# Turning q and x1 by DMA transposes instead of TensorE transposes

**Trace summary.** One profiled execution on the slowest core, in us unless ns is written; L12 is line 12 of the kernel. 1 busy time (PEld: TensorE's weight loads), 2 busy tenths in 40 slices (PEclk: granted clock), 3 DMA queues, 4 the chain that ended last, 5 costly groups with the idle time before them and its releaser, 6 DMA issues.

```text
span 2940.8 us, 49799 instructions; the slowest of 8 cores (2928.3 to 2940.8 us)
## 1 busy us (share of the span) xinstructions
PE 2891.7 (98%) x18008; PEld 1699.2 (58%) x18008; DVE 2107.6 (72%) x2665; ACT 902.5 (31%) x1531; POOL 497.5 (17%) x442
## 2 busy tenths in 40 slices
PE   8999999999999999999999999999999999999998
PEld 3444444444454444456888888888854444444443
DVE  7867698889877777765766666665567767676773
ACT  4444200113343343245444334433311111111112
POOL 0001133331121111121111111111121212121210
PEclk9999999999999999999999999999999999999999
DMA  6577633364343333336445434442643333333331
GB/s 193 181 231 226 205 111 119 112 198 135 94 136 94 101 114 105 91 112 218 147 152 164 157 135 142 157 150 102 221 165 114 144 116 143 124 134 123 135 129 43
DMA packets 176367, 417.17 MB, mean 142 GB/s; under 512 B 13488, under 2 KB 95424, under 8 KB 166144
## 3 DMA queue, kind: packets, MB, share of 16 engines
q1 hardware_dynamic: 135936, 266.38, 28.3%
q0 software_dynamic: 40192, 147.61, 14.4%
HBM read 270.29 MB, written 143.66 MB: 141 GB/s over the span
## 4 chain that ended last, share of the span: by engine, by line
PE 89%; DVE 4%; DMA 3%; issue 2%; ACT 1%; DVEq 0%; SPq 0%; ACTq 0%; POOL 0%; POOLq 0%
PE p L1057 13%; PE p L1059 13%; PE p L1102 13%; PE p L1103 13%; PE p L830 7%; PE p L833 7%; PE p L832 7%; PE p L999 2%; PE p L1004 2%; PE p L1003 2%; PE p L1000 2%; PE p L1001 2%; PE p L1002 2%; DMA gsl<-w2r 1%; DMA gsl<-w1r 1%
## 5 line engine op out<-in xcount | busy, mean ns | idle before, releaser
L1057 PE MATMUL p<-boph,w1s 128*128 128x256 bf16 x3584 | 782.9, 273 | 0.7 <-DVE st L2081 0.5
L1059 PE MATMUL p<-bopl,w1s 128*128 128x256 f16 x3584 | 782.9, 273 | 0.0
L1057 PEld LDWEIGHTS p<-boph,w1s 128*128 128x128 fp8e4 x3584 | 350.7, 98 | 42.7 <-issue 1.9
L1059 PEld LDWEIGHTS p<-bopl,w1s 128*128 128x128 fp8e4 x3584 | 350.6, 98 | 40.5
L1102 PE MATMUL p<-w2b,fS 128*128 128x512 fp8e4 x768 | 292.7, 381 | 4.1 <-DVE rb L2232 4.1
L1103 PE MATMUL p<-w2b,lS 128*128 128x512 fp8e4 x768 | 292.6, 381 | 0.0
L1102 PE MATMUL p<-w2b,fA 128*128 128x512 fp8e4 x512 | 194.0, 379 | 0.0
L1103 PE MATMUL p<-w2b,lA 128*128 128x512 fp8e4 x512 | 194.0, 379 | 0.0
L2088 DVE TENSOR_TENSOR lA<-fA 128x2048 f16<-128x2048 f32 x48 | 139.8, 2912 | 63.0 <-DMA fA<-hd 63.0
L2088 DVE TENSOR_TENSOR lS<-fS 128x2048 f16<-128x2048 f32 x64 | 169.5, 2649 | 5.1 <-DVE fS L2102 0.5
L833 PE MATMUL p<-wqT_,xlo 128*128 128x512 bf16 x448 | 170.1, 380 | 0.0
(11 more groups left out here) (332 smaller groups left out, 5811.9 us busy)
## 6 DMA issues: line engine op xcount, KB each, us to landing
hd<-st POOLq DMA_DIRECT2D x128, 512.0 KB, 5.8
fA<-hd SPq DMA_DIRECT2D x64, 1024.0 KB, 6.8
gsl<-w1r SPq DMA_DIRECT2D x32, 512.0 KB, 4.9
gsl<-w2r SPq DMA_DIRECT2D x32, 512.0 KB, 5.3
wsl<-w1r SPq DMA_DIRECT2D x32, 512.0 KB, 3.9
xt<-xtm SPq DMA_DIRECT2D x32, 512.0 KB, 3.6
x1bd<-x POOLq DMA_DIRECT2D x32, 512.0 KB, 3.0
x1td<-x1T POOLq DMA_DIRECT2D x32, 512.0 KB, 4.3
```

Source lines behind the costliest of these rows:

```text
L1057: e.matmul(bank[:, 0:256], w1s[:, j, i, c, :], boph[g % 2][:, i, c, :], start=(not adds and c == 0), stop=False, skip_group_check=adds)
L1059: last = e.matmul(bank[:, 0:256], w1s[:, j, i, c, :], bopl[g % 2][:, i, c, :], start=False, stop=(c == 3), skip_group_check=adds)
```

**Starting point.**

- median time (3 runs): 2942.4 us (2940.55 to 3276.63)
- profiled execution, its time: 2942.53 us
- its span, slowest core: 2940.8 us (cores 2928.3 to 2940.8)
- TensorE busy: 2891.7 us (98%)
- VectorE busy: 2107.6 us (72%)
- ScalarE busy: 902.5 us (31%)
- granted TensorE clock: 0.996 to 0.997 on every core
- HBM read, written: 270.29 MB, 143.66 MB

**Task.**

```python
# x: (16, 2048, 1024), 16 heads of 64
q, k, v = proj(Wq, bq), proj(Wk, bk), proj(Wv, bv)
q_kern, k_kern = exp(q - max(q)), exp(k - max(k))
kv = einsum('bhsd,bhse->bhde', k_kern, v)
denom = einsum('bhqd,bhd->bhq', q_kern, k_kern.sum(2)) + 1e-06
y = einsum('bhqd,bhde->bhqe', q_kern, kv) / denom[..., None]
x = layernorm(x + y @ Wo.T + bo)                  # x1 below
h = relu(x @ quantize(W1).T + b1)                 # ternary weights, d_ff = 4096
x = layernorm(x + h @ quantize(W2).T + b2)
```

**Patch.** q is normalised, split into a high and a low bf16 part as it lies in SBUF (ACT `q_hi`, DVE `q_lo`), and each part is turned by a DMA transpose that SP issues. x1 is not turned any more, and `x1td` is gone: the quarters are loaded from `x1bd` with tokens on partitions, sums are formed there, and each of the seven operands is split into `xth` and `xtl`, two slots each, and turned by two DMA transposes into `boph` and `bopl`. For the next group one operand is formed every two steps. The TensorE transposes, the PSUM copies behind them and their waits go; the order of ScalarE, VectorE and SP around them is changed accordingly.

```diff
+        def turn_q(n, r):
+            hi, lo = q_parts(n, r)
+            if n:
+                e.wait_ge(t_o, 2 * (n - 1) + r + 1)
+            e.wait_ge(s_qh, 2 * n + r + 1)
+            e.dma_start_transpose(out=qTh[r][:], in_=hi[:]).then_inc(d_qt[r], 16)
+            e.wait_ge(v_ql, 2 * n + r + 1)
+            e.dma_start_transpose(out=qTl[r][:], in_=lo[:]).then_inc(d_qt[r], 16)
...
-                e.dma_start(out=xq[i][:], in_=x1td[g, :, 4 * dh:4 * dh + 4, 256 * th:256 * th + 256]
+                t = 4 * g + 2 * th
+                e.dma_start(out=xq[i][:], in_=x1bd[t:t + 2, :, 512 * dh:512 * dh + 512].rearrange("s p d -> p s d")
                             ).then_inc(d_xq[i], 16)
+        def turn_x(g, i):
+            k, b, _ = operand(g, i)
+            if g >= 2:
+                e.wait_ge(t_p, 7 * NJ * (g - 1))
+            e.wait_ge(s_xo, k + 1)
+            e.dma_start_transpose(out=boph[g % 2][:, i, :, :], in_=xth[b][:]).then_inc(d_xh[b], 16)
+            e.wait_ge(v_xo, k + 1)
+            e.dma_start_transpose(out=bopl[g % 2][:, i, :, :], in_=xtl[b][:]).then_inc(d_xl[b], 16)
...
+        def hi_slots(g):
+            return (2, 4, 6, 8, 10, 12, 13) if g == 0 else (1, 3, 5, 7, 9, 11, 13)
+        def lo_slots(g):
+            return (3, 5, 7, 9, 11, 13, 14) if g == 0 else (2, 4, 6, 8, 10, 12, 14)
...
                 if j == 0:
-                    e.wait_ge(v_xo, 7 * g + i + 1)
+                    _, b, n = operand(g, i)
+                    e.wait_ge(d_xh[b], n)
+                    e.wait_ge(d_xl[b], n)
...
-                    e.matmul(bank[:, 0:256], w1s[:, j, i, c, :], boph[g % 2][:, i, c, :],
+                    e.matmul(bank[:, 0:256], w1s[:, j, i, c, :], boph[g % 2][:, i, c::4, :],
...
-                    elif n >= 2:
-                        q_transposed(n - 1, 0)
-                        if n > 2:
-                            q_transposed(n - 1, 1)
...
-                        x1_transposed(n - 2, 0, (p4, p5))
...
-                        x1_transposed(n - 2, 1, (p6, p7))
...
         def q_hi(n, r):
-            for rr in range(2):
-                e.wait_ge(t_qtr, 4 * n + 2 * r + rr + 1)
-                if n:
-                    e.wait_ge(t_o, 2 * (n - 1) + r + 1)
-                e.activation(qTh[r][:, 4 * rr:4 * rr + 4, :].rearrange("p a b -> p (a b)"),
-                             q_banks(n, r)[rr][:, :], AF.Identity).then_inc(s_qTh, 1)
+            e.wait_ge(v_qn, 2 * n + r + 1)
+            e.activation(q_parts(n, r)[0][:], qs[r][:], AF.Identity).then_inc(s_qh, 1)
```

More of the change, by code:

```diff
@@ L40 @@
 NSLAB = 64
+QT0 = 16 * NSLAB // 2
 AT_COM = 0
@@ L68 @@
 NM = 16
+NPROD = 7
 VW = HD + 1
@@ L296, in build_program, with q_parts @@
     wo, qb, qs, mh, ml = two(m, "wo"), two(m, "qb"), two(m, "qs"), m["mh"], m["ml"]
-    qprod = stack(AT_WV + 8192 * 3 + 16384 + 12288, AT_X, [("qprod", [128, D], F32)])["qprod"]
+    at_qb = AT_WV + 8192
+    at_qprod = AT_WV + 8192 * 3 + 16384 + 12288
+    qprod = stack(at_qprod, AT_X, [("qprod", [128, D], F32)])["qprod"]
+    m = stack(at_qprod, AT_X, [("qh00", [128, D], BF16), ("ql00", [128, D], BF16)])
+    qh_first, ql_first = [m["qh00"]], [m["ql00"]]
+    m = stack(at_qb, AT_X, [("qh0", [128, D], BF16), ("ql0", [128, D], BF16),
+                            ("qh1", [128, D], BF16), ("ql1", [128, D], BF16)])
+    qh, ql = two(m, "qh"), two(m, "ql")
+    m = stack(AT_RA + 36864, SB_END, [("qh01", [128, D], BF16), ("ql01", [128, D], BF16)])
+    qh_first.append(m["qh01"])
+    ql_first.append(m["ql01"])
+    def q_parts(n, r):
+        return (qh[r], ql[r]) if n else (qh_first[r], ql_first[r])
     m = stack(AT_RA, SB_END, [("bq_r", [128, D], F32), ("ksrep", [128, D], F32),
@@ L309, in build_program @@
     bq_r, ksrep, bo_r, u2q, u3q = (m[n] for n in ("bq_r", "ksrep", "bo_r", "u2q", "u3q"))
-    qTh, qTl, xt, x1, x1T, nm, den = (two(m, n) for n in ("qTh", "qTl", "xt", "x1", "x1T", "nma", "den"))
+    qTh, qTl, xt, x1, nm, den = (two(m, n) for n in ("qTh", "qTl", "xt", "x1", "nma", "den"))
     kvTh, kvTl, junk, lnt = (m[n] for n in ("kvTh", "kvTl", "junk", "lnt"))
@@ L322, in wo_at @@
         return (wo[0], wo[1], wok[0], wok[1])[pr % 4]
[L325 to L329, removed]
+    m = stack(AT_W, AT_B1, [("xq0", [128, 2, 512], F32), ("xq1", [128, 2, 512], F32),
+                             ("xq2", [128, 2, 512], F32), ("xq3", [128, 2, 512], F32),
+                             ("tT1", [128, 2, 512], F32), ("tT2", [128, 2, 512], F32),
+                             ("tN4", [128, 2, 512], F32),
+                             ("xth0", [128, 1024], BF16), ("xth1", [128, 1024], BF16),
+                             ("boph0", [128, 7, 8, 128], BF16), ("bopl0", [128, 7, 8, 128], F16),
                              ("s1p0", [128, 256], F32), ("s1p1", [128, 256], F32),
@@ L332, in build_program @@
     xq = [m[f"xq{i}"] for i in range(4)]
-    tT1, tT2, tT3, tN4 = m["tT1"], m["tT2"], m["tT3"], m["tN4"]
+    tT1, tT2, tN4, xth = m["tT1"], m["tT2"], m["tN4"], two(m, "xth")
     boph, bopl, s1p, u2p = [m["boph0"]], [m["bopl0"]], two(m, "s1p"), two(m, "u2p")
     m = stack(AT_B1, AT_RB, [("w1s", [128, NJ, 7, 4, 128], F8),
-                               ("u3p0", [128, 256], F32), ("u3p1", [128, 256], F32)])
-    w1s, u3p = m["w1s"], two(m, "u3p")
+                               ("u3p0", [128, 256], F32), ("u3p1", [128, 256], F32),
+                               ("xtl0", [128, 1024], F16), ("xtl1", [128, 1024], F16)])
+    w1s, u3p, xtl = m["w1s"], two(m, "u3p"), two(m, "xtl")
     m = stack(AT_RB, SB_END, [(f"st{q}{b}", [128, 2, 4, 128], F32) for q in (11, 12, 21, 22) for b in (0, 1)] +
-              [("boph1", [128, 7, 4, 256], BF16), ("bopl1", [128, 7, 4, 256], F16),
+              [("boph1", [128, 7, 8, 128], BF16), ("bopl1", [128, 7, 8, 128], F16),
                ("vsl0", [128, D], F32), ("vsl1", [128, D], F32),
@@ L422, in build_program @@
     s_ks1, s_vs1, s_v11, s_qs1 = mk("s_ks1"), mk("s_vs1"), mk("s_v11"), mk("s_qs1")
-    s_kvt, s_mh, s_qexp, s_qTh, s_x1T, s_ln1 = (mk(f"s_{n}") for n in ("kvt", "mh", "qexp", "qTh", "x1T", "ln1"))
+    s_kvt, s_mh, s_qexp, s_qh, s_ln1 = (mk(f"s_{n}") for n in ("kvt", "mh", "qexp", "qh", "ln1"))
     s_s1, s_h11, s_h21, s_h22, s_xo = mk("s_s1"), mk("s_h11"), mk("s_h21"), mk("s_h22"), mk("s_xo")
@@ L434, in build_program @@
     v_km, v_qm, v_kva, v_kvb, v_ksr = (mk(f"v_{n}") for n in ("km", "qm", "kva", "kvb", "ksr"))
-    v_kvt, v_ml, v_qd, v_qn, v_qTl = (mk(f"v_{n}") for n in ("kvt", "ml", "qd", "qn", "qTl"))
+    v_kvt, v_ml, v_qd, v_qn, v_ql = (mk(f"v_{n}") for n in ("kvt", "ml", "qd", "qn", "ql"))
     v_o, v_ln1, v_db1, v_xt, v_xo, v_v2 = mk("v_o"), mk("v_ln1"), mk("v_db1"), mk("v_xt"), mk("v_xo"), mk("v_v2")
@@ L520, in token_tile, with operand @@
         return 2 * n + 1 - r
-    def q_banks(n, r):
-        return PB[2 * r:2 * r + 2] if n == NM - 1 or (n == 0 and r == 0) else PB[4 + 2 * r:6 + 2 * r]
+    def operand(g, i):
+        k = NPROD * g + i
+        return k, k % 2, 16 * (k // 2 + 1)
+    X_LO = (2, 4, 5, 7, 8, 9, 10)
+    def hi_slots(g):
+        return (2, 4, 6, 8, 10, 12, 13) if g == 0 else (1, 3, 5, 7, 9, 11, 13)
+    def lo_slots(g):
+        return (3, 5, 7, 9, 11, 13, 14) if g == 0 else (2, 4, 6, 8, 10, 12, 14)
+    SUM_SLOTS = (1, 2, 4, 8)
     def tiles(u):
@@ L721, in sync_program @@
                 load_quarters(0)
+            if n == 1:
+                turn_q(0, 0)
+                turn_q(0, 1)
             if n:
+                turn_q(n, 0)
                 load_xt(n, 0)
-                load_xt(n, 1)
+                turn_q(n, 1)
+                if n < NM - 1:
+                    load_xt(n, 1)
             if n == NS:
@@ L728, in sync_program @@
                 load_ksrep(1)
-            if n == 4:
+            if n == 6:
                 load_wo(1, range(4))
-        e.wait_ge(t_qtr, 4 * NM)
+        turn_x(0, 0)
+        for r in range(2):
+            e.wait_ge(d_qt[r], QT0 + 32 * NM)
         for j in range(4):
             load_w1(j)
+        turn_x(0, 1)
+        load_xt(NM - 1, 1)
+        for i in range(2, 7):
+            turn_x(0, i)
         e.wait_ge(t_o, 2 * NM)
@@ L753, in sync_program @@
                     load_w2_slab(mm + 1, step // 2 - 1)
-        e.wait_ge(v_xo, 7 * NG)
+            if g + 1 < NG and j in lo_slots(g):
+                turn_x(g + 1, lo_slots(g).index(j))
+        for b in range(2):
+            e.wait_ge(d_xh[b], 8 * NPROD * NG)
+            e.wait_ge(d_xl[b], 8 * NPROD * NG)
         e.wait_ge(t_p, 7 * NJ * (NG - 1))
@@ L877, in q_product @@
                 e.wait_ge(d_wkq[i], 32)
-            if n == 3 and i in (2, 3):
+            if n == 5 and i in (2, 3):
                 e.wait_ge(v_kvt, 4)
@@ L927, in kv_transposed @@
             else:
-                e.wait_ge(v_qe, 18)
+                e.wait_ge(v_qe, 30)
             for rr in range(2):
@@ L959, in merged @@
```

(137 more changed lines are left out.)

62 lines of the change are left out of this document (12 added, 50 removed).

**Forecast.** TensorE was taken as the limit in the q stage and at the start of the first FFN phase; 2942 - 56 for transposes + 4 for exposed ends = 2890 us, range 2874 to 2925 us.

**After the run.** About level: a run takes 0.26% less time than it did.

| | before | changed |
|---|---|---|
| median time | 2943.35 us (9 runs, lowest 2940.55) | 2937.67 us (9 runs, lowest 2932.41) |
| ratio of the times, 95% interval | | 0.9974 [0.9963, 0.9984] |
| profiled execution: time, span | 2942.53, 2940.8 us | 2932.41, 2930.8 us |
| spans of the eight cores, mean | 2933.8 us | 2923.0 us |

The ratio and all that follows compare undisturbed executions; the medians of this table and of later runs also hold executions in which one die ran slower. The kernel is 0.26% faster: a clear difference, but small beside the 56 us of transposes that left TensorE.

The account below looks back on a forecast made before the run.

Parts of the forecast that it names:

- the gross gain: q stage and start of first FFN phase: 512 transposes at 0.109 us of TensorE leave the limiting path, 56 us.
- q's transposes hide: q stage: four DMA transposes per iteration hide behind the next iteration's products, with landing estimated from a 4.3 us store.
- the pace within a group: FFN phase: at 6.14 us a step, two transposes have 12.3 us, enough for 8.6 us in series.
- the counter-case: FFN phase: transposes holding the queue 8 us make seven groups wait 14 us each; about 2988 us; slower given 0.17.
- exposed are only the ends: Last q before the last output projection, and seven operands through two slots before the first FFN step: 4 us together.

**Why the prediction was wrong.**

It gave 2890 us, 52 us less, with a range from 2874 to 2925. The kernel became 0.26% faster, 2932 to 2938 us, and the mean span of the cores fell by 10.8 us.

**The main cause: x1's half of the change gives back in the first FFN phase more than it wins in the q stage.** With q turned by DMA transposes and x1 still turned by TensorE (q's half alone) the kernel took 2924 to 2927 us, with both turned by DMA 2932 to 2938. Turning x1 by DMA too (x1's half) shortens the q stage by 19.0 us (695.4 to 676.4) and lengthens the FFN phase by 25.0 (790.8 to 815.8, means of eight cores). The kernel before had 785.5 there.

**Right: the gross gain.** 512 transposes at 0.109 us of TensorE are 56 us. Late q iterations fell from 42.3 to 38.5 us, no less than the 32 x 0.109 = 3.5 us that leave each, and where a block of transposes stood the next matmul now follows after 0.22 us.

**Right: q's transposes hide.** They land after 3.2 to 3.3 us (medians), and the output projection waited 0.9 us for one of them in all, on core 5.

**Right: the pace within a group.** Two transposes had 12.3 us and land after 3.2 and 4.6 us (medians). That an issue would hold the queue for 8 us throughout, the counter-case, did not come; single issues did take up to 10.4 us beside the weight loads.

**Wrong: "exposed are only the ends", sized at 4 us.** This is the step that failed: the ends were put at 4 us, and the FFN phase gave back 30.3 us, at three places:

- The first step, from the first FFN matmul to the first copy s1p, stands 15.6 us longer (1.2 to 16.8). Of its waits on core 5, 12.2 us are for s1p, a copy of a product that was done at about 1320 us. ScalarE works in order and makes the copy only behind the high parts of all seven operands, for which it waited 13.0 us until transposes had landed and slots were free, and behind the layer norm of the last rows: the last high part came at 1327.78 us, the copy at 1336.66. SP issued the last of the 14 transposes at 1331.43 us, 12 us after the first FFN matmul. The forecast gave no date for any of this, and did not ask what else the DMA engines do there: 16 loads of weights, 8 of quarters. On the page of the kernel before they are busy for 6 tenths of the slice in which the phase starts.
- Groups 1 and 3 grew from 98.5 and 97.8 to 104.3 us each. ACT, which works in order, came to the next operand before its quarters had landed, and the copy s1p that TensorE needs stood behind; or the last pair of operands, turned in step 14 of 16, landed after its group had begun. With the operands formed in steps 2 to 12, both groups took 98.3 to 98.9 us on all cores, though group 0 then grew from 99.2 to 104.5. The forecast compared the pace of the transposes with the steps, not the dates at a group's two ends.
- The rest, about 2 us, are the other groups (30.3 - 15.6 - 5.8 - 6.5 = 2.4).

What holds the first step up was tried from three sides. Four slots instead of two for each part of the first group's operands took 7.1 us from it, and group 0, the first 16 steps, gave 5.1 back. The first four weight loads, moved from SP's queue to GpSimd's, changed nothing. 112 transposes that no engine but SP waits for, added to the kernel with q's half alone, cost the FFN phase 13.4 us, all in group 0, where the loads behind them came late. So transposes on SP's queue cost time at the phase's start even when nothing else waits for them; but SP also waited 10.3 us for them to land there, which it does not in the changed kernel, so the cost of the traffic alone is not shown. How the 15.6 us divide between slots, traffic and the order in ScalarE is not settled; s1p put ahead of the operands in that order was not tried.

**Not seen: the start of the q stage.** Of the transposes 496 stood there, 54.1 us; the stage got 37.5 us shorter. Iterations without transposes gain the full sum only where TensorE is the limit. The third took 51.3 us instead of 47.1, and PE's waits in the whole stage on that core rose from 9.7 to 21.3 us: for `ml` 8.2 (2.6 before), the low part of x, `xlo`, 4.1 and the low part of the turned kv, `kvTl`, 3.6, all formed by VectorE. That the new order of VectorE's work there is the reason is read from these waits; it was not tried. More than half of the loss comes with q's half: alone it took 27.9 us of transposes out and made the stage 18.5 us shorter (713.9 to 695.4).

The sum: 54.1 - 37.5 = 16.6 us missing in the q stage, 30.3 + 1.7 in the FFN phase, which had 16 transposes (1.7 us) of its own. 56 - 16.6 - 32.0 = 7 us remain; with 3.6 us from the stages that the change doesn't touch, that is the 10.8 us by which the mean span fell.

**What to carry to other kernels.**

When work moves from the limiting engine to DMA, compare dates, not rates: for each consumer, when the last piece is asked for, how long it lands, and what else the DMA engines carry at that time. A new wait on an engine that works in order also delays whatever stands behind it; a short copy on ScalarE that TensorE needs was enough here, in the first step and at the turn of a group. And time the halves of a change apart: here the second half took as many transposes out of TensorE as the first and made the kernel slower.

**What the runs showed of the hardware.**

A transpose of 256 KB by DMA looks cheap alone and is dear in a crowd. In the q stage it landed after 3.2 to 3.3 us (medians). By the time that the SP queue's packets took, 64 of them (q's half alone: 31.6% of 2925.5 us against 28.3% of 2940.8) cost 92 us of all 16 engines, 1.44 us or 182 GB/s each; the 112 idle ones, partly beside weight loads (39.4% of 2938.4 us), 2.08 us or 126 GB/s each. These are estimates, since packets that wait beside others count as busy. The Trainium skill, in "DMA: Bandwidth & Descriptors", section "Latency and other measured facts", gives 261 GB/s as the effective bandwidth of a transposing DMA with a non-contiguous middle dimension, measured on one kernel, and about 350 to 400 for the contiguous case; the estimates from these traces are lower than both.

After the stand in the first FFN step the matmuls followed each other at 0.21 us instead of 0.11 for some 2.5 us (1337.7 to 1340.3), at the lower of the two granted clocks; the loss by this alone is near 1.3 us, an estimate: half of that stretch. "TensorE: Matmul & The Clock Gate" of the Trainium skill, Part 1, says that an idle array is put to 1.2 GHz; the granted clock of 0.50 from 1330 to 1340 us agrees.
